# Sums of a graph network's tiles: added up with 128 tiles on the partitions, in 26 chunks

### What does this kernel compute?

```python
h = relu(layernorm(x))
# layer 0, twice: two linear maps of the 48 edge attributes give each edge its own weights
w = relu(edge_attr_48 @ w1 + b1) @ w2 + b2
msg = einsum('ei,eij->ej', h[dst], w_a) , einsum('ei,eij,ec->ejc', h[dst], w_b, sh1)
out = segment_sum(msg, src, N) / maximum(count, 1)      # then a batch norm; the second time 16 columns
x = x + node1
# layer 1
h = relu(layernorm(x))
m = silu(einsum('ei,ej,ijh->eh', h[dst], edge_attr_8, W_msg_tp) * norm)
agg = segment_sum(m @ W_msg_lin, src, N)
u = silu(einsum('ni,nh,ihk->nk', h, agg, W_upd_tp) * norm) @ W_upd_lin
return x + h + u
```

### Which lines change?

The tile sums are stored with the tile ahead of the node (`(G, GU, P, F)` in place of `(G, P, GU * F)`), so that a store writes a run of F numbers for each node and tile in place of one of 4F. When they are read back, each partition holds one tile, and not one group of four: a chunk is 32 groups (128 tiles), and not 128 groups, with one product to a slice and not four. The first chunk has 8 groups, and 25 full ones follow; the last of them is left to `behind`, which had the 40 groups that were over. The hooks now run 25 times through the slices, and not 6 times; in the third pass, whose body has 16 groups, two slices go to a body. `walk` places them accordingly. Padding records name the node 97p in place of node 0, with p the partition that the record comes from.

```diff
@@ -37,6 +37,12 @@
+def chunk_ends(groups):
+
+    per = P // GU
+    return list(range(groups % per or per, groups + 1, per))
+
+
 class Ring:
...
@@ -64,14 +70,16 @@
     def walk(self, eng, step, groups, hook=None, slot_of_hook=0, slices=0):
-        bodies, chunk = -(-groups // self.size), P // self.size
-        starts = [chunk * (c + 1) + -(-8 // self.size) for c in range(groups // P)] if hook else []
+        bodies = -(-groups // self.size)
+        each = max(1, self.size // 8)
+        runs = slices // each
+        starts = [-(-end // self.size) + max(1, 8 // self.size) for end in chunk_ends(groups)[:-1]] if hook else []
         def body(b, c=None):
             for slot in range(self.size):
                 step((b, slot))
-                if c is not None and slot == slot_of_hook:
-                    hook(c, b - starts[c])
+                if c is not None and slot % (self.size // each) == slot_of_hook:
+                    hook(c, each * (b - starts[c]) + slot // (self.size // each))
         def loop(a, b, c=None):
             b = min(b, bodies - 2)
...
@@ -84,11 +92,11 @@
         done = 2
         for c, a in enumerate(starts):
             loop(done, a)
-            loop(a, a + slices, c)
-            done = a + slices
+            loop(a, a + runs, c)
+            done = a + runs
         loop(done, bodies)
         for b in range(bodies - 2, bodies + 2):
-            body(b, next((c for c, a in enumerate(starts) if a <= b < a + slices), None))
+            body(b, next((c for c, a in enumerate(starts) if a <= b < a + runs), None))
 RING4 = Ring(RING)
...
@@ -124,9 +132,9 @@
     rec_d = nc.dram_tensor("rec_sorted", (G, GU, P, UNIT * REC), F32, kind="Internal").ap()
     cmp_d = nc.dram_tensor("cmp_sorted", (G, P, GROUP * CMP), F32, kind="Internal").ap()
-    sum0_d = nc.dram_tensor("sums0", (G, P, GU * F0), F32, kind="Internal").ap()
-    sum1_d = nc.dram_tensor("sums1", (G, P, GU * NS), F32, kind="Internal").ap()
-    sum2_d = nc.dram_tensor("sums2", (G, P, GU * NS), F32, kind="Internal").ap()
+    sum0_d = nc.dram_tensor("sums0", (G, GU, P, F0), F32, kind="Internal").ap()
+    sum1_d = nc.dram_tensor("sums1", (G, GU, P, NS), F32, kind="Internal").ap()
+    sum2_d = nc.dram_tensor("sums2", (G, GU, P, NS), F32, kind="Internal").ap()
     tab0_d = nc.dram_tensor("table0", (N, NS), F32, kind="Internal").ap()
     tab1_d = nc.dram_tensor("table1", (N, T0), F32, kind="Internal").ap()
     tab2_d = nc.dram_tensor("table2", (N, NS * 8), F32, kind="Internal").ap()
...
@@ -263,14 +271,18 @@
                     nc.gpsimd.memset(pad[:, :, :], 0.0).then_inc(fill_ready, 1)
                     pool.wait_ge(fill_ready, 1)
-                    nc.gpsimd.memset(pad[:, :, SMALL + C_NLO:SMALL + C_NLO + 1], 1.0).then_inc(fill_ready, 1)
+                    nc.gpsimd.memset(pad[:, :, SMALL + C_NLO:SMALL + C_NLO + 1], 1.0)
+                    nc.gpsimd.iota(pad[:, 0, SMALL + C_DST:SMALL + C_DST + 1], pattern=[[0, 1]], base=0,
+                                   channel_multiplier=N // P, allow_small_or_imprecise_dtypes=True).then_inc(fill_ready, 1)
                     nc.gpsimd.iota(iota_n[:, :], pattern=[[-1, P]], base=0, channel_multiplier=0,
...
@@ -794,35 +806,38 @@
     def __init__(self, nc, sh, sum_d, F, tot, tag):
         self.nc, self.sh, self.F, self.tot, self.tag = nc, sh, F, tot, tag
-        self.sums = sum_d.rearrange("g l x -> g (l x)")
+        self.sums = sum_d.rearrange("g u l f -> (g u) (l f)")
         self.lc = 1 << ((512 // F).bit_length() - 1)
         self.slices = P // self.lc
-        self.run = self.lc * GU * F
+        self.run = self.lc * F
+        self.ends = chunk_ends(sh.G)
+
+    def tiles(self, c):
+        return slice(self.ends[c - 1] * GU if c else 0, self.ends[c] * GU)
     def in_pass(self, sbp, semp, sums_out, bank):
-        ring = len(sums_out)
         nc, sh, F, lc, run, slices = self.nc, self.sh, self.F, self.lc, self.run, self.slices
-        part = sbp(f"part{self.tag}", [P, lc, GU, F], F32)
+        part = sbp(f"part{self.tag}", [P, run], F32)
         part_in, part_used, added = semp(f"part_in{self.tag}"), semp(f"part_used{self.tag}"), semp(f"added{self.tag}")
+        def rows(c):
+            return self.tiles(c).stop - self.tiles(c).start
+
         def sync(sp, c, s):
-            for k in range(ring):
-                sp.wait_ge(sums_out[k], 16 * (P // ring) * (c + 1))
+            for k in range(len(sums_out)):
+                sp.wait_ge(sums_out[k], 16 * len(range(k, self.ends[c], len(sums_out))))
             sp.wait_ge(added, c * slices + s + 1)
-            sp.dma_start(part[:, :, :, :].rearrange("k l u f -> k (l u f)"),
-                         self.sums[c * P:(c + 1) * P, bass.ds(s * run, run)]).then_inc(part_in, 16)
+            sp.dma_start(part[0:rows(c), :], self.sums[self.tiles(c), bass.ds(s * run, run)]).then_inc(part_in, 16)
         def tensor(pe, c, s):
             pe.wait_ge(part_in, 16 * (c * slices) + 16 * s + 16)
-            for u in range(GU):
-                last = nc.tensor.matmul(ps_of(sh, bank, lc * F), sh.owner[:, c * GU + u, :], part[:, :, u, :],
-                                        start=(u == 0), stop=(u == GU - 1))
-            last.then_inc(part_used, 1)
+            nc.tensor.matmul(ps_of(sh, bank, run), sh.owner[0:rows(c), c, :], part[0:rows(c), :], start=True,
+                             stop=True).then_inc(part_used, 1)
         def vector(dve, c, s):
             dve.wait_ge(part_used, c * slices + s + 1)
             here = self.tot[:, bass.ds(s * lc, lc), :]
-            nc.vector.tensor_tensor(here, here, ps_of(sh, bank, lc * F).rearrange("b (l f) -> b l f", f=F), ALU.add)\
+            nc.vector.tensor_tensor(here, here, ps_of(sh, bank, run).rearrange("b (l f) -> b l f", f=F), ALU.add)\
               .then_inc(added, 1)
         def clear(dve):
...
@@ -831,31 +846,27 @@
     def behind(self, sbp, semp):
         nc, sh, F, lc, run, slices = self.nc, self.sh, self.F, self.lc, self.run, self.slices
-        done = sh.G // P
-        R = sh.G - done * P
-        part = sbp(f"last{self.tag}", [R, slices, lc, GU, F], F32)
+        last = len(self.ends) - 1
+        part = sbp(f"last{self.tag}", [P, slices, run], F32)
         last_in = [semp(f"last_in{self.tag}{s}") for s in range(slices)]
         last_summed, tot_ready = semp(f"last_summed{self.tag}"), semp(f"tot_ready{self.tag}")
         def sync(sp):
             for s in range(slices):
-                sp.dma_start(part[:, s].rearrange("k l u f -> k (l u f)"),
-                             self.sums[done * P:, s * run:(s + 1) * run]).then_inc(last_in[s], 16)
+                sp.dma_start(part[:, s, :], self.sums[self.tiles(last), s * run:(s + 1) * run]).then_inc(last_in[s], 16)
         def tensor(pe):
             for s in range(slices):
                 pe.wait_ge(last_in[s], 16)
-                for u in range(GU):
-                    last = nc.tensor.matmul(ps_of(sh, s, lc * F), sh.owner[0:R, done * GU + u, :], part[:, s, :, u, :],
-                                            start=(u == 0), stop=(u == GU - 1))
-                last.then_inc(last_summed, 1)
+                nc.tensor.matmul(ps_of(sh, s, run), sh.owner[:, last, :], part[:, s, :], start=True, stop=True)\
+                  .then_inc(last_summed, 1)
             pe.wait_ge(tot_ready, slices)
         def vector(dve):
             for s in range(slices):
                 dve.wait_ge(last_summed, s + 1)
                 here = self.tot[:, s * lc:(s + 1) * lc, :]
-                nc.vector.tensor_tensor(here, here, ps_of(sh, s, lc * F).rearrange("b (l f) -> b l f", f=F), ALU.add)\
+                nc.vector.tensor_tensor(here, here, ps_of(sh, s, run).rearrange("b (l f) -> b l f", f=F), ALU.add)\
                   .then_inc(tot_ready, 1)
             dve.wait_ge(tot_ready, slices)
         return sync, tensor, vector
...
@@ -1026,8 +1037,8 @@
                 if exists(n, -3, G):
                     slot = moved(n, -3)[1]
                     sp.wait_ge(sums_ready, count(n, -3))
-                    sp.dma_start(sum_d[bass.ds(index(n, -3), 1)].rearrange("o p x -> p (o x)"),
-                                 sums[:, slot].rearrange("p u f -> p (u f)")).then_inc(sums_out[slot], 16)
+                    sp.dma_start(sum_d[bass.ds(index(n, -3), 1)].rearrange("o u p f -> p (o u) f"), sums[:, slot])\
+                      .then_inc(sums_out[slot], 16)
             walk(sp, step, G, lambda c, s: add_sync(sp, c, s), 0, totals.slices)
             for k in range(RING):
                 if layer == 0:
...
@@ -1445,8 +1456,8 @@
                 if exists(n, -4, G):
                     slot = moved(n, -4)[1]
                     sp.wait_ge(sums_ready, count(n, -4))
-                    sp.dma_start(sum_d[bass.ds(index(n, -4), 1)].rearrange("o p x -> p (o x)"),
-                                 sums[:, slot].rearrange("p u f -> p (u f)")).then_inc(sums_out[slot], 16)
```

(22 more changed lines are left out.)

### What does the profiler show before the change?

How to read it: one execution, slowest core, us unless ns; L and a number is a source line. 1 busy time by engine, 2 the same in 40 slices (tenths; PEclk the granted TensorE clock), 3 DMA queues, 4 the chain that set the end, 5 groups by cost and what they waited for, 6 DMA issues and landing times. The chain is left out here.

```text
span 16755.2 us, 297044 instructions
## 1 busy us (share of the span) xinstructions
PE 13477.0 (80%) x76916; PEld 10094.0 (60%) x76916; DVE 9808.7 (59%) x19803; ACT 8197.6 (49%) x24807; POOL 12025.6 (72%) x12553
## 2 busy tenths in 40 slices
PE   5777777765699999999979999999997677777777
PEld 3555555555466666666657666666664666666664
DVE  7554444443466666666656666666664555555554
ACT  0222222222266666666646666666664555555552
POOL 3777777777677777777757777777774777777772
PEclk7555555555567777677666766767766777777776
DMA  1222222222233333333342333333334222222222
GB/s 43 81 84 86 86 86 86 87 86 86 65 59 77 62 73 77 61 75 77 59 66 53 63 60 56 63 58 58 63 56 62 65 75 70 70 75 75 70 70 40
DMA packets 1974307, 1157.76 MB, mean 69 GB/s; under 512 B 1672562, under 2 KB 1845076, under 8 KB 1967288
## 3 DMA queue, kind: packets, MB, share of 16 engines
q1 hardware_dynamic: 1521964, 637.14, 15.8%
q0 software_dynamic: 452144, 518.19, 15.1%
HBM read 761.53 MB, written 392.54 MB: 69 GB/s over the span
## 5 line engine op out<-in xcount | busy, mean ns | idle before, releaser
L1047 POOL DMA_INDIRECT xs_c<-table,at_c x6464 | 6115.3, 946 | 2132.9 <-issue 1874.1
L1124 PE MATMUL ps<-w_part_c,hid_c 97*128 97x320 bf16 x19392 | 4296.3, 393 | 558.4 <-DVE prod_c L1172 549.3
L646 POOL DMA_INDIRECT rec_sorted<-rec,to x3125 | 3031.8, 970 | 1046.1 <-issue 945.2
L1124 PEld LDWEIGHTS ps<-w_part_c,hid_c 97*128 97x128 bf16 x19392 | 2335.0, 125 | 1963.6 <-DVE prod_c L1172 623.0
L1172 DVE TENSOR_TENSOR prod_c<-ps,xs_c 128x640 f32<-128x640 f32 x3232 | 2527.1, 819 | 1613.5 <-DMA xs_c<-table,at_c 1148.7
L1471 POOL DMA_INDIRECT ys<-table,at x2828 | 2737.0, 968 | 865.8 <-issue 814.4
L1136 PEld LDWEIGHTS ps<-msg_c,owns_c 128*128 128x128 f32 x12928 | 2207.7, 252 | 456.2 <-DVE msg_c L1187 221.5
L1180 DVE TENSOR_REDUCE msg_c<-prod_c 128x40 f32<-128x640 f32 (+1 forms) x3232 | 2479.4, 809 | 0.0
L1136 PE MATMUL ps<-msg_c,owns_c 128*128 128x29 f32 (+1 forms) x12928 | 2135.1, 307 | 195.9 <-DVE msg_c L1187 128.7
L699 PE MATMUL ps<-w1s,attr_t 49*128 49x96 f32 x6250 | 1511.7, 425 | 886.9 <-ACT attr_t L618 883.1
L699 PEld LDWEIGHTS ps<-w1s,attr_t 49*128 49x128 f32 x6250 | 1363.1, 323 | 1284.6 <-ACT attr_t L618 1155.0
(11 more groups left out here) (266 smaller groups left out, 14886.4 us busy)
## 6 DMA issues: line engine op xcount, KB each, us to landing
recs_c<-rec_sorted SPq DMA_DIRECT2D x1616, 170.0 KB
xs_c<-table,at_c POOLq DMA_INDIRECT x6464
in<-in_ea SPq DMA_DIRECT2D x125, 600.0 KB
rec_sorted<-rec,to POOLq DMA_INDIRECT x3125
part<-sums SPq DMA_DIRECT2D x48, 1024.0 KB
sums<-sums_c SPq DMA_DIRECT2D x808, 58.0 KB
ys<-table,at POOLq DMA_INDIRECT x2828
part<-sums SPq DMA_DIRECT2D x48, 928.0 KB
```

The source lines that it names most:

```text
L646: nc.gpsimd.indirect_dma_start(out=rec_rows, out_offset=bass.IndirectOffsetOnAxis(ap=to[:, s, k:k + 1], axis=0), in_=rec[:, s, k, :], in_o ...
L1047: nc.gpsimd.indirect_dma_start(out=xs[:, slot, t, :], out_offset=None, in_=tab_d, in_offset=bass.IndirectOffsetOnAxis(ap=at[:, slot, t:t + ...
L1124: last = nc.tensor.matmul(ps[:, 2 + t, 0:320], hid[:, n[1] % 2, t, part // 2, :], w_part[:, part, :], start=(part == 0), stop=(part == 2))
```

### How long did it take before?

| what | value |
|---|---|
| time, median of 3 runs | 16753.28 us (16750.88 to 16777.1) |
| the profiled execution's own time | 16756.94 us |
| its span | 16755.2 us |
| busy: PE, DVE, ACT, POOL | 80%, 59%, 49%, 72% |
| mean granted TensorE clock (share of full speed) | 0.669 |
| queue q1 (loads and stores of SyncE) | 1521964 packets, 637.14 MB, 15.8% of 16 DMA engines' span |
| queue q0 (indirect DMAs of GpSimd) | 452144 packets, 518.19 MB, 15.1% |
| loads of `part`, of `last` | 96, 16 |

### What did the forecast say?

GpSimd's gathers were taken to bound the passes, with no gain there; at the pass ends 78 us from products, about 10 from additions, a few from padding, perhaps 10 lost to loads, gave 16,680 us, range 16,635 to 16,760.

### Faster or slower?

Change in run time: -0.9%.

The changed kernel takes 16622.87 us (median of 4 runs, 16592.42 to 16635.95), the kernel before beside it 16764.64 us. The ratio is 0.991, with a 95% interval of 0.9898 to 0.9923: 142 us less, nearly twice the gain that was forecast.

The account below looks back on a forecast made before the run.

Parts of the forecast that it names:

- GpSimd sets the pace of the passes and they gain nothing: Inside the passes: GpSimd issues a gather each 1.25 to 1.27 us and sets the pace, so no gain is expected.
- 304 further additions on VectorE: Inside the passes: estimated at 190 us over 12 ms, fitting into the idle time of VectorE, busy 66% at most.
- a quarter of the last chunk's products saves 78 us: At the three pass ends: a quarter of the matmuls, 49.81 us becoming about 12.5, plus 20.5 us gained at each other place.
- waiting for the loads could take 10 us back: In the last chunks: if slices' loads, 4.4 us from issue to first product, set the pace, some 10 us are lost.
- shorter additions in the tails give 10 us: Tails of the first and third pass: 4.91 us of matmuls become 1.2, giving about 10 us.
- spread-out padding nodes give no more than a few: Padding records naming different nodes: expected to give no more than a few us.
- the smaller stores might slow the passes: 931,000 more packets at 28 ns, 1.6 ms per DMA engine; if GpSimd slowed 1.5%, the time would be 16,860 us.

### Why was the prediction right in direction and too small?

The forecast was 16,680 us (16,635 to 16,760), some 75 us faster, with 74% for faster. The time is 16622.87 us against 16764.64 beside it, 142 us less: the right way, by nearly twice the size, and 12 us below the range.

- **That GpSimd sets the pace of the passes and they gain nothing: right for all but the end of the second pass.** 320 gathers in 400 us before and after, and the third pass took 3597.7 and 3601.5 us from first to last gather. The 304 further additions on VectorE and the 974,560 further packets of the first DMA queue were taken in without a longer pass. What slowed GpSimd in the last 28 gathers of the second pass was in no row that the forecast used.
- **That a quarter of the last chunk's products saves 78 us: right in its path, and 13 us too small.** From the issue of the last chunk's loads to the use of the totals the three places fell from 121.8 to 30.4 us, by 91.4, the largest part of the gain. The forecast divided the matmuls by four at the same speed. But the clock changed as well. With the fourfold count put back and 128 partitions read, the three places took 72.4 us, against 32.3 in the changed kernel on the same chip; with the fourfold count and 40 partitions, as in the old kernel, 118.3. With 40 partitions TensorE was granted 0.50 of its clock through stretches in which it never paused, and with 128 it was granted 1.00. How much of the gain is the clock's depends on the order in which one counts. With all the products, it is 46 us. With a quarter of them there is less for it to speed up: the old kernel's products took 49.81, 27.62 and 27.62 us, a quarter of that at the old clock would be 26.3, which saves the 78 of the forecast, and in the changed kernel they took 8.02, 5.38 and 5.80. So the clock gave 7 us more, an estimate; the last 6 are shorter waits around the products, not taken apart.
- **That waiting for the loads could take 10 us back: it did not.** In the changed kernel TensorE waited for them 9.6, 14.9 and 10.6 us in the three places; in the old one it had waited 13.7, 18.2 and 11.8.
- **That shorter additions in the tails give 10 us: about half.** The tail is the time from a pass's last gather to the issue of the last chunk's loads. With different padding nodes in the old kernel and in the changed one, the tail of the third pass fell from 34.0 to 22.7 us, but that of the first rose from 12.9 to 18.7, as two of its additions now come after the last group: 5.5 us net.
- **That spread-out padding nodes give no more than a few: this is the step that failed.** With that edit alone the kernel took 16732.6 us against 16811.56, 79 us less (45 to 89 by the interval); its trace shows 56 us, 41 in the three tails and 15 at the end of the second pass. The forecast put this term at next to nothing without a row or a reason. But at the end of each pass about 57 tiles (an estimate) are padding throughout, and each of their gathers read one row 128 times. Over the last 50 us of gathers in the second pass a gather's packet took 727 ns of a DMA engine, and 63 ns with different nodes; the 16 engines were 94% busy, and 23%. So the gathers landed late: VectorE began on the last group 16.2 us after its gather, and 2.4 us with different nodes. There the landing set the pace, and not GpSimd.
- **That the smaller stores might slow the passes: they did not.** The first queue's share rose from 15.8% of 16755.2 us to 19.7% of 16612.4, 625 us on each of 16 engines, or 10 ns for each further packet, where the forecast had taken 28.

The main causes, then: the last chunks' products, 91 of the 142 us, and the padding's one node, 56 us in the trace of the kernel with that edit alone (79 by its device time); the shorter additions give 5, and some 10 us elsewhere go the other way, no more than the passes differ from one execution to the next.

### What carries over to other kernels?

Before calling a wait at the end of a stage small, look at its last few groups by themselves: averages over a pass hide a tail in which every record is padding, and filling padding with one index turns its gathers into 128 reads of one row. Any different rows do, neighbours as well. Where TensorE alone is waited for, put the sum over as many partitions as there are: it saves products, and here, with the same count of products, it also doubled the granted clock.

### What did the runs show of the hardware that was not expected?

**Partitions and the granted clock.** In three places, 464 or 512 columns of f32 to a product, TensorE worked 44.00 us of 44, 20.00 of 20 and 20.00 of 20 at a granted clock of 0.50 (1.2 GHz) while its products read 40 partitions. With 128 partitions, the same count and the same loads, the clock rose to 1.00 (2.4 GHz) in all three, and a matmul of 464 columns went from 974 to 552 ns. In the changed kernel, with a quarter of the products, the mean over each place was 0.80, 0.67 and 0.63. The Trainium skill ("TensorE: Matmul & The Clock Gate", section "What's actually happening") says that the lower clock is the default and that activity releases it. The rise with 128 partitions agrees; the 44 us without a pause at 0.50 show that being busy did not suffice.

**The same work at two clocks.** The work on the nodes at the kernel's end reads 80 partitions. In the kernel after, and in the kernel with node 6250 as the only padding node, its granted clock by the windows was

```profile
16490.00:16600.00 110.00, 92.58 (x175) 37.63 (x173) 57.38 (x87) 10.89 (x37) 0.00 (x0) 0.50 0.00 0
```

```profile
16510.00:16610.00 100.00, 74.17 (x222) 33.00 (x220) 78.71 (x114) 12.96 (x44) 0.00 (x0) 0.90 0.00 0
```

0.50 in one and 0.90 in the other, for the same stage of the work. From the issue of the last chunk's loads to the end the first took 181.5 us and the second 130.1. What tipped it is not shown; a comparison that hangs on 50 us has to look at this stretch.

**Reading one row 128 times.** At the end of the second pass (rows of 112 bytes) a gather's packet took 727 ns of a DMA engine when all 128 records of a tile named node 0, 539 ns when they named node 6250, 63 ns with nodes 97 apart and 46 ns with neighbouring nodes. With node 0 the last 28 gathers took 50.2 us, 1.79 us each, where they take 1.25 with different rows; with node 6250 they kept 1.25. In the third pass (512 bytes) GpSimd kept its pace, but VectorE's last product with gathered rows began 25.9 us after the last gather, and 2.6 with different rows. In the first (64 bytes) the last pair of such products began 13.1 us after it, and 6.1 with different rows, part of it behind an addition on TensorE. Why one row is slow to read again and again is not shown.

**Small stores.** Runs of 64 to 116 bytes, four times as many, cost on average 10 ns of a DMA engine for each further packet: the first queue moved 637 MB before and after, and its share of 16 engines' time rose from 15.8% of 16755.2 us to 19.7% of 16612.4. The Trainium skill ("DMA: Bandwidth & Descriptors", section "Specifications") asks for transfers of at least 512 bytes for the full rate. The longer time for the same bytes agrees. The passes had room for it: the DMA share was 0.48 and 0.49 in the two stretches shown of the first pass, and it took 4041.5 us from first to last gather before and 4045.5 after.
